# Another order for the weight scale and the first query tiles at the beginning of a fused attention and feed-forward kernel

**Profile.** One profiled execution on the slowest core, in us unless ns is written; L12 is line 12 of the kernel. 1 busy time (PEld: TensorE's weight loads), 2 busy tenths in 40 slices (PEclk: granted clock), 3 DMA queues, 4 the chain that ended last, 5 costly groups with the idle time before them and its releaser, 6 DMA issues.

```text
span 1658.8 us, 38674 instructions
## 1 busy us (share of the span) xinstructions
PE 1619.2 (98%) x11031; PEld 905.2 (55%) x11031; DVE 1347.5 (81%) x5383; ACT 1219.8 (74%) x3492; POOL 1140.1 (69%) x3048
## 2 busy tenths in 40 slices
PE   4998999999999999999999999999999999999999
PEld 2665545555555555555555555555555555544444
DVE  7997888897888888988988888888888888754444
ACT  5787767787888888888888888888888888632222
POOL 5777757877787777777877777778778778522121
PEclk9999999999999999999999999999999999999999
DMA  5532323333433333333334333333433333043333
GB/s 172 105 77 64 77 58 78 75 82 76 78 81 80 84 79 83 84 81 80 85 81 81 84 78 80 81 84 81 82 83 82 81 83 71 21 97 98 97 98 96
DMA packets 292068, 137.48 MB, mean 83 GB/s; under 512 B 255522, under 2 KB 256445, under 8 KB 291856
## 3 DMA queue, kind: packets, MB, share of 16 engines
q1 hardware_dynamic: 288108, 128.19, 35.1%
q10 hardware_dynamic: 3748, 6.82, 1.1%
HBM read 67.16 MB, written 6.55 MB: 44 GB/s over the span
## 4 chain that ended last, share of the span: by engine, by line
PE 87%; DVE 5%; issue 2%; POOL 2%; ACT 2%; DMA 2%; SPq 0%; POOLq 0%; ACTq 0%; DVEq 0%
PE bank L234 22%; PE bank L236 22%; PE bank L235 22%; PE bank L927 5%; PE bank L929 5%; PE bank L863 2%; PE bank L943 1%; DVE scratch L1636 1%; PE bank L973 1%; PE bank L982 1%; PE bank L974 1%; DMA scratch<-scratch 1%; DVE hb L248 1%; PE bank L956 1%; PE bank L958 1%
## 5 line engine op out<-in xcount | busy, mean ns | idle before, releaser
L234 PE MATMUL bank<-wh,scratch 128*128 128x512 f16 (+1 forms) x1656 | 629.4, 380 | 5.1 <-DVE scratch L1636 2.9
L236 PE MATMUL bank<-wh,scratch 128*128 128x512 f16 (+1 forms) x1656 | 629.0, 380 | 0.0
L235 PE MATMUL bank<-wl,scratch 128*128 128x512 f16 (+1 forms) x1656 | 628.9, 380 | 0.0
L1285 ACT ACTIVATE scratch<-bank,rc 128x128 f16<-128x128 f32 (+2 forms) x1456 | 396.2, 383 | 68.9 <-DVE rc L1628 44.4
L1636 DVE SCALAR_TENSOR_TENSOR scratch<-bank,rc,scratch 128x128 f16<-128x128 f32 (+2 forms) x1456 | 389.7, 340 | 43.1 <-ACT scratch L1285 43.1
L248 DVE BATCH_NORM_STATS2 hb<-bank 128x6 f32<-128x128 f32 (+1 forms) x1656 | 345.7, 277 | 13.1 <-PE bank L236 10.7
L236 PEld LDWEIGHTS bank<-wh,scratch 128*128 128x128 f16 (+1 forms) x1656 | 165.4, 100 | 193.3 <-issue 1.7
L234 PEld LDWEIGHTS bank<-wh,scratch 128*128 128x128 f16 (+1 forms) x1656 | 165.2, 100 | 160.2 <-DMA scratch<-scratch 8.2
L235 PEld LDWEIGHTS bank<-wl,scratch 128*128 128x128 f16 (+1 forms) x1656 | 165.4, 100 | 152.3 <-issue 2.3
L663 POOL TENSOR_TENSOR scratch<-xh,scratch 128x512 f16<-128x512 f32 (+1 forms) x182 | 210.5, 1157 | 19.6 <-ACT scratch L1261 19.6
L927 PE MATMUL bank<-scratch 128*128 128x132 f16 (+3 forms) x1616 | 204.5, 220 | 3.5 <-POOL scratch L685 2.4
(11 more groups left out here) (277 smaller groups left out, 2758.2 us busy)
## 6 DMA issues: line engine op xcount, KB each, us to landing
scratch<-in_ctx_dram SPq DMA_DIRECT2D x181, 256.0 KB, 2.9
scratch<-in_x_dram SPq DMA_DIRECT2D x50, 256.0 KB, 2.9
scratch<-scratch SPq DMA_TRANSPOSE x462, 2.4
out_dram<-scratch ACTq DMA_DIRECT2D x25, 256.0 KB, 2.3
qu<-in_L_xattn_w_in_dram SPq DMA_DIRECT2D x4, 512.0 KB, 7.6
qu<-in_L_xattn_w_out_dram SPq DMA_DIRECT2D x1, 2048.0 KB, 11.3
qu<-in_L_ffn_W_dram SPq DMA_DIRECT2D x1, 1024.0 KB
scratch<-scratch SPq DMA_DIRECT2D x24, 32.0 KB, 1.9
```

What stands on the lines that cost most here:

```text
L234: nc.tensor.matmul(bank[0:n, :], hi, w_hi, start=start, stop=False, skip_group_check=True)
L235: nc.tensor.matmul(bank[0:n, :], hi, w_lo, start=False, stop=False, skip_group_check=True)
L236: return nc.tensor.matmul(bank[0:n, :], lo, w_hi, start=False, stop=stop, skip_group_check=True)
L1285: last = nc.scalar.activation(kh[0:n, k, h, 2:RC], bank[0:n, n_h * D:n_h * D + D], ACT.Copy, scale=rc[0:n, k, h:h + 1])
```

**Old kernel.**

| | before |
|---|---|
| time, median of 3 runs | 1657.95 us (1657.55 to 1658.76) |
| the profiled execution | 1660.57 us, its span 1658.8 us |
| PE busy | 1619.2 us (98%) |
| DVE busy | 1347.5 us (81%) |
| ACT busy | 1219.8 us (74%) |
| POOL busy | 1140.1 us (69%) |
| PE in slices 1 and 2 of 40 (41.5 us each) | 4 and 9 tenths |
| PE share of the chain of work that ended last | 87% |

**Task.**

```python
# x (32, 100, 512), ctx (32, 722, 512), 8 heads of 128
def proj(t):                                   # for queries and keys
    return layer_norm(t, ln_g, ln_b) @ w_in.T  # w_in (1024, 512), reshaped by head
f_q, f_k = proj(layernorm(x)), proj(ctx)       # values are the keys' projection
mixed = cw * cosine(f_q, f_k) + vw * cosine * decorr_scale + ww * outer(q_ratio, k_ratio)
# decorr_scale: from the correlation of the centred f_q; cw, vw, ww: a small network on the means
x = x + concat_heads(mixed @ f_k) @ w_out.T + b_out
idx = argmax(log_softmax(logits) - log(-log(u)))
return x + layernorm(x) @ W[idx] + b[idx]
```

**Modification.** Only the beginning (the weights and the first query tiles) and the place of a few small pieces is changed.

- VectorE: the largest gain and bias are found before and between the reductions of the weights. The moments of tile 0 come behind all of those reductions. The scale is made ahead of the first `fold_bias`. The moments and the affine terms of tile 1 come before the second half's folds, those of tile 2 behind all the low weights. Both statistics of tile 0 come before the moments of tile 3.
- GpSimd: the eight products with the gain stand in one row; `query_low` and `query_sum_rows` of tile 0 follow. The five constants made from the scale move here from VectorE.
- ScalarE: five heads lose their last column before the deviation of tile 0 (two before); the rest is reordered too.
- TensorE: two heads are turned ahead of the 128 maxima, and heads 2 and 3 before and behind the spreading of the largest. The first projection of tile 0 stands before the last turns of the second half, and takes each chunk of the weights as its low part is there; before, it waited for all four.
- The choice of the feed-forward matrix, its load and the work on it move one step later.

```diff
--- before.py
+++ after.py
@@ -554,9 +554,9 @@
                     if has(i + XR):
                         sp.wait_ge(q_xhat, i + 1)
                         sp.dma_start(xin[:, i % XR, :], xf[rows(i + XR), :]).then_inc(q_ld[i % XR], 16)
-                    if i == 2:
+                    if i == 3:
                         routed.append(load_routed())
-                    if i == 3:
+                    if i == 4:
                         load_routed_bias(routed[0])
                 over_tiles(0, QT - 1, query_step)
 
@@ -755,9 +755,15 @@
                 for h in range(H):
                     pool.wait_ge(ld_w[h // 2], 16)
                     pool.tensor_tensor(w_g[:, h, :], w_raw[:, h, :], g_bc, ALU.mult).then_inc(w_gain, 1)
-                    if h == H - 3:
-                        query_low(0, 0)
-                        query_sum_rows(0, 0)
+                query_low(0, 0)
+                pool.wait_ge(w_power, 4)
+                alpha = chain(pool, w_alpha)
+                alpha(pool.tensor_scalar(col(INV_A), col(WP), 1.0 / XS, None, ALU.mult))
+                alpha(pool.tensor_tensor(col(INV_A2), col(INV_A), col(INV_A), ALU.mult))
+                alpha(pool.tensor_scalar(col(C_NUM), col(INV_A2), 1.0 / (D - 1), None, ALU.mult))
+                alpha(pool.tensor_scalar(col(C_DENK), col(C_NUM), 0.5, None, ALU.mult))
+                alpha(pool.tensor_scalar(col(C_DENQ), col(C_NUM), 0.5 / QR_SCALE, None, ALU.mult))
+                query_sum_rows(0, 0)
                 query_low(1, 1)
                 pool.wait_ge(w_bias, H)
                 query_sum_rows(1, 1)
@@ -771,8 +777,8 @@
                         query_sum_rows(i + 2, k)
                     else:
                         key_low(i + 2 - QT)
-                    if 3 <= i < 3 + CH:
-                        routed_minus_last((i - 3,))
+                    if 4 <= i < 4 + CH:
+                        routed_minus_last((i - 4,))
                     if 13 <= i < 13 + CH:
                         routed_low((i - 13,))
                 over_tiles(0, QT - 1, query_step)
@@ -850,9 +856,15 @@
                     wait(pe, q_qcl, 2 * i + half - 3)
                     if half == 1:
                         wait(pe, q_hat1, i - 1)
-                    if i == 0:
-                        pe.wait_ge(wt_lo, 4 * half + 4)
                     project(Q_PR[(2 * k + half) % 4], xTh[:, k], xTl[:, k], P, half).then_inc(q_proj, 1)
+
+                def first_query_proj(half):
+                    pe.wait_ge(q_th[0], query_turned(0))
+                    at = slice(half * HW, half * HW + HW)
+                    for c in range(CH):
+                        pe.wait_ge(wt_lo, half * CH + c + 1)
+                        last = split_product(Q_PR[half], P, xTh[:, 0, c, :], xTl[:, 0, c, :], wh[:, c, at], wl[:, c, at], c == 0, c == CH - 1)
+                    last.then_inc(q_proj, 1)
 
                 def query_turn_hat(i, k, half):
 
@@ -990,9 +1002,9 @@
                         last = nc.tensor.transpose(ZT[0:3 * FR, at:at + P], zf[:, s].rearrange("p c b k -> p (c b k)"), ident[:, :])
                     last.then_inc(z_t, 1)
 
-                def turn_weights(half, chunks):
-
-                    for k in range(HH):
+                def turn_weights(half, chunks, heads=range(HH)):
+
+                    for k in heads:
                         if CH - 1 in chunks:
                             pe.wait_ge(w_bias, half * HH + k + 1)
                         pe.wait_ge(w_sub, half * HH + k + 1)
@@ -1030,15 +1042,17 @@
 
                 pe.wait_ge(ident_ready, 2)
                 pe.wait_ge(const_ready, 1)
+                turn_weights(0, range(CH - 1), (0, 1))
                 turn_tops(w_bound, MAX, col(WMAXP), TOPS)
-                turn_weights(0, range(CH - 1))
+                turn_weights(0, range(CH - 1), (2,))
                 spread_top(w_bound, TOP_THERE, cf[0:1, WTOP:WTOP + 1], TOP)
+                turn_weights(0, range(CH - 1), (3,))
                 turn_weights(0, (CH - 1,))
                 turn_weights(1, range(CH - 1))
+                first_query_proj(0)
                 pe.wait_ge(w_power, 1)
                 turn_weights(1, (CH - 1,))
-                query_proj(0, 0, 0)
-                query_proj(0, 0, 1)
+                first_query_proj(1)
 
                 def query_step(i, k):
                     if i == 0:
@@ -1386,30 +1400,26 @@
                     act.wait_ge(w_neg, h + 1)
                     nc.scalar.activation(w_g[:, h, 0:DIM - 1], w_g[:, h, 0:DIM - 1], ACT.Identity, bias=last_col[:, h:h + 1]).then_inc(w_sub, 1)
 
-                less_last(0)
-                less_last(1)
+                for h in range(HH + 1):
+                    less_last(h)
                 query_deviation(0, 0)
-                less_last(2)
+                less_last(HH + 1)
                 query_normalise(0, 0)
                 query_high(0, 0)
-                less_last(3)
-                less_last(4)
                 act.wait_ge(w_power, 4)
                 for n in range(CH - 1):
                     weights_high(n)
-                less_last(5)
+                for h in range(HH + 2, H):
+                    less_last(h)
+                weights_high(CH - 1)
                 query_deviation(1, 1)
-                weights_high(CH - 1)
-                less_last(6)
                 query_normalise(1, 1)
                 query_high(1, 1)
-                less_last(7)
+                for n in range(CH, 2 * CH):
+                    weights_high(n)
                 query_deviation(2, 0)
-                for n in range(CH, 2 * CH - 1):
-                    weights_high(n)
                 query_normalise(2, 0)
                 query_high(2, 0)
-                weights_high(2 * CH - 1)
 
                 def query_step(i, k):
                     if i == 0:
@@ -1739,57 +1749,53 @@
                                            op0=ALU.mult, op1=ALU.add, accum_out=w_g[:, h, DIM - 1:DIM]).then_inc(w_bias, 1)
                     dve.wait_ge(w_bias, h + 1)
 
+                dve.wait_ge(ld_g, 16)
+                link(v.tensor_reduce(cf[0:1, GMAX:GMAX + 1], g_bc[0:1, :], AX.X, ALU.max, apply_absolute_value=True))
                 for n in range(WP2):
                     dve.wait_ge(ld_w[n], 16)
                     last = v.tensor_reduce(w_top[:, n:n + 1], w_raw[:, 2 * n:2 * n + 2, :], AX.XY, ALU.max, apply_absolute_value=True)
-                    if n == 1:
-                        query_moments(0, 0)
+                    if n == 0:
+                        dve.wait_ge(ld_b, 16)
+                        link(v.tensor_reduce(cf[0:1, BMAX:BMAX + 1], b_bc[0:1, :], AX.X, ALU.max, apply_absolute_value=True))
+                        link(v.tensor_scalar(cf[0:1, BMAX:BMAX + 1], cf[0:1, BMAX:BMAX + 1], DIM / XB / 2.0, None, ALU.mult))
+                        link(v.tensor_tensor(cf[0:1, GMAX:GMAX + 1], cf[0:1, GMAX:GMAX + 1], cf[0:1, BMAX:BMAX + 1], ALU.max))
                 link(last)
                 v.tensor_reduce(col(WMAXP), w_top, AX.X, ALU.max).then_inc(w_bound, 1)
-                query_affine(0, 0)
-                dve.wait_ge(ld_g, 16)
-                dve.wait_ge(ld_b, 16)
-                link(v.tensor_reduce(cf[0:1, GMAX:GMAX + 1], g_bc[0:1, :], AX.X, ALU.max, apply_absolute_value=True))
-                link(v.tensor_reduce(cf[0:1, BMAX:BMAX + 1], b_bc[0:1, :], AX.X, ALU.max, apply_absolute_value=True))
-                link(v.tensor_scalar(cf[0:1, BMAX:BMAX + 1], cf[0:1, BMAX:BMAX + 1], DIM / XB / 2.0, None, ALU.mult))
-                link(v.tensor_tensor(cf[0:1, GMAX:GMAX + 1], cf[0:1, GMAX:GMAX + 1], cf[0:1, BMAX:BMAX + 1], ALU.max))
+                query_moments(0, 0)
                 dve.wait_ge(w_bound, TURNED_TOPS)
                 link(v.tensor_reduce(cf[0:1, TMP:TMP + 1], TOPS, AX.X, ALU.max))
                 v.tensor_tensor(cf[0:1, WTOP:WTOP + 1], cf[0:1, GMAX:GMAX + 1], cf[0:1, TMP:TMP + 1], ALU.mult).then_inc(w_bound, 1)
-                fold_bias(0)
+                query_affine(0, 0)
                 dve.wait_ge(w_bound, TOP_SPREAD)
                 power_of_two(v, chain(dve, w_power), col(WMAX), col(WP), col(WS), 1.0, TOP)
-                for h in range(1, HH):
+                for h in range(HH):
                     fold_bias(h)
-                query_moments(1, 1)
                 for n in range(CH):
                     weights_low(n)
-                    if n == 1:
-                        query_affine(1, 1)
-                query_moments(2, 0)
+                    if n == CH - 2:
+                        query_moments(1, 1)
+                query_affine(1, 1)
                 for h in range(HH, H):
                     fold_bias(h)
-                query_affine(2, 0)
                 for n in range(CH, 2 * CH):
                     weights_low(n)
-
-                alpha = chain(dve, w_alpha)
-                alpha(v.tensor_scalar(col(INV_A), col(WP), 1.0 / XS, None, ALU.mult))
```

(40 more changed lines are left out.)

**After the run.** The edit hardly moved the run time (-0.19%).

The changed kernel takes 1655.06 us in the median of 21 runs (1652.98 to 1657.6), the kernel before 1658.42 us in 21 runs beside it (1656.82 to 1660.49). The ratio is 0.9981, with a 95% interval of 0.9975 to 0.9987: 3.2 us less (0.0019 of 1658.42), between 2.2 and 4.1 us; the two medians by themselves lie 3.4 us apart. So it is faster, and by about 0.2%.

The account below looks back on a forecast made before the run. TensorE was taken as the bound behind the first 40 us, its start set by tile 0's statistics: square at about 35.7 us, not 39.62, so 3.9 us earlier, 3.6 us at slow pace, giving 1654.4 us, range 1652.8 to 1656.8 us.

Parts of the forecast that it names:

- What bounds: Behind the first 40 us TensorE is hardly ever idle; the gain is how far its first steady work moves forward.
- The scale: Start-up: scale at about 17.2 us, before 18.96 us; VectorE waits for the deviation behind ScalarE's table load, ending near 15.7 us.
- VectorE's sum: VectorE from scale through folds, tile 1's moments and affine terms, low weights and last moments: tile 0's statistics complete at 35.1 us.
- ScalarE's high part of tile 2: Ahead of tile 0's square: ScalarE still has it in hand at 35.1 us, so it squares at about 35.7 us.
- TensorE's pace in the second projection: Tile 0's second projection: if still at the slow 0.63 us per matmul, the gain is 3.6 us, not 3.9 us.
- nothing later gives this back, except some tenths: After tile 0's square: the gain stays, except some tenths on GpSimd.
- The size of the first gain: At ScalarE's square of tile 0: 3.9 us earlier, or 3.6 us with TensorE slow in the second projection.
- The queue on GpSimd: GpSimd's work on tile 2 now stands before tile 0's variance parts and gives back some tenths.
- The range: Whole kernel's time: 1652.8 to 1656.8 us around the predicted 1654.4 us.
- The nearly even chances of a gain above and below 0.2%: Whole kernel: faster by over 0.2% 0.52, within 0.2% 0.44; slower by over 0.2% had 0.04.

**Why the prediction was right, and where it missed.**

The change makes the kernel faster by 3.2 us (1658.4 to 1655.1 us in the medians), where 3.6 us and 1654.4 us were predicted. The main cause: tile 0 of the queries, on which TensorE's steady work waits, is through its statistics (means and variances by head) 5 us sooner. ScalarE squares them at 34.65 us in place of 39.62 us. Of these 5 us, 1.6 us are lost again before the steady work begins, and 3.37 us stay.

Two parts of the change are shown to be needed for this. With the first half's projection put back behind the last turns of weights, the square came at 38.05 us, and of the 3.37 us won at a load of keys near 226 us 1.03 us were left (1657.1 us beside 1658.8 us before). With the five constants and the choice of the feed-forward matrix put back on VectorE between the low weights and the statistics, the square came at 37.44 us, and 1.01 us were left (1657.0 us). In both the interval of the time reaches the kernel before. The earlier projection alone, in the kernel before, moved the square by 0.14 us, and the ratio was 1.0000. Each part opens the way for the other. In the kernel before, VectorE's list set the first half's statistics (37.64 us), and the second half's waited 0.20 us for TensorE (38.69 us); with TensorE earlier, all wait for VectorE's list (37.80 to 39.45 us). The earlier scale, 17.17 us in place of 18.96 us, brought the low weights forward with the new order of the folds; no run has that part by itself, so its share is not shown.

Point by point:

- **What bounds.** It was said that TensorE is the bound behind the first 40 us and that the gain is what its first steady work moves. Right: 3.37 us won at the start of tile 0's correlation (48.49 to 45.12 us) are still 3.37 us at the load of keys at 226 us, and the time fell by 3.2 us.
- **The scale.** Said: 17.2 us, held up by the table load behind five heads, and not by the maxima. Measured: 17.17 us, but the reason is only half right. The table load ended at 15.59 us (14.31 + 1.28), and the affine terms that wait behind it at 16.34 us; the spreading of the largest weight, which comes from the maxima, ended at 16.39 us. The first step of the scale stands behind the affine terms in VectorE's list, needs the spread value, and started at 16.43 us. So the wait for the maxima ended last, by 0.05 us, and without the table load the scale would have come no earlier. What made that wait long was one product of single values on VectorE, which took 1.03 us beside GpSimd where such a product takes 0.15 us with GpSimd idle; the prediction has no term for it.
- **VectorE's sum.** Said: four folds to 21.2 us, tile 1 to 25.3, four folds to 29, low weights to 32, statistics complete at 35.1 us. Measured: 20.9, 24.9, 28.5, 31.3 and 34.0 us. The terms were too large by 1.1 us together: the first four folds took 3.7 us from the scale on in place of 4.0 us (the costs named for them, three of 0.7 us and one of twice that, add up to 3.5 us), the last four low weights 2.73 us in place of 2.96 us, and what follows them 2.8 us in place of 3.1 us. ScalarE's high part of tile 2 did stand ahead of the square for some 0.6 us, as said.
- **TensorE's pace in the second projection.** Said: perhaps still slow, at a cost of 0.3 us. It was not slow. Thirteen turns ahead of the first projection follow one another from 20.99 us on, and from 24.13 us each matmul took 0.38 us in place of 0.63 us.
- **The step that failed: "nothing later gives this back, except some tenths".** It gave back 1.7 us in the profiled execution (5.00 us won at the first turn of tile 0's hats, its projection scaled by the norms; 3.34 us at the second). The size of the first gain was put at 3.9 or 3.6 us and was 5.0 us, so the two misses nearly cancel, and that the predicted time came so near is in part luck. The prediction did not ask what TensorE does while it waits for the hats: the whole projection of tile 0 and the first half of tile 1 now end earlier than VectorE and ScalarE can follow, so that it idles 2.08 us where it had idled 0.60 us, and its granted clock then was 0.50 from 38 to 41 us. With ten throw-away matmuls in that stretch the clock stayed at 1.00 and the second turn came 0.87 us sooner.
- **How often the clock falls there.** Not in every execution: with one sum on GpSimd moved and the idle 2.08 us left in place, the profiled execution kept its clock. Over the timed executions, 18 of 32 of the two kernels with the idle stretch had a mean granted clock of 0.998 or less, and 4 of 22 of the two kernels with it filled. One low stretch as in the profile takes 0.001 from the mean.
- **The queue on GpSimd.** It was named as good for "some tenths". Hidden under the clock it was the second hold-up, 0.8 us: with the stretch filled and tile 2's sum of rows moved behind the variance parts, the second turn came at 39.92 us in place of 40.75 us. In the time this cannot be told apart (0.9976 in place of 0.9978).
- **The range.** 1652.8 to 1656.8 us holds 1655.06 us. The nearly even chances of a gain above and below 0.2% were fair: 0.19% was measured, with an interval that reaches over both.

Two things stay open. The mean clock of a timed execution does not say where in it the clock was low; a second idle stretch, 2.2 to 2.5 us near 230 us where the tiles change from queries to keys, was followed by a fall in three of eight profiles. And the kernel before lost its clock near 394 us with TensorE busy in the whole stretch before; what brought that on is not known. It makes up 1.8 us of the 5.4 us between the two profiled spans.

**What to carry to other kernels.**

When a start-up is a web of lists on five engines, moving one operation forward gains only up to the next list: here about 1.0 us of 3.4 us was left at a load near 226 us when one of two parts was taken out, and one part alone left nothing. After working out how much sooner the bottleneck engine starts, work out where it will now stand idle, as an engine that is fed too early waits for the others, here for 2.1 us, and for TensorE that wait can be paid a second time in its clock, here with 1.7 us. One profile does not tell how often; look at the mean clock of every timed execution too, and ask whether the profiled one is typical. And look at what two hold-ups hide from each other: the faster one shows only once the slower is gone.

**What the runs showed of the hardware.**

- **The clock after an idle stretch.** With 2.08 us of idle TensorE ahead of the first turn of tile 0's hats, one execution (the changed kernel) had a granted clock of 0.50 from 38 to 41 us and one (the sum of rows moved) had 1.00. With 3.32 and 3.79 us idle, in two other kernels, it fell both times, and behind 2.2 to 2.5 us near 230 us in three of eight profiles. The Trainium skill, in TensorE: Matmul & The Clock Gate, What's actually happening, says "the default state is throttled, and activity releases the throttle"; in the changed kernel, with matmuls one behind the other from 36.85 us on, the clock was back at 1.00 by 43 us, which agrees.
- **The clock can fall with TensorE busy.** In the kernel before the granted clock was 0.50 from 394 to 396 us, and TensorE's busy time was 2.00 of 2 us in that stretch and in each of the five ahead of it (384 to 394 us).
- **The granted clock can miss a slow stretch.** In the kernel before the column reads 1.00 from 31 to 35 us, while the first matmuls there took 0.63 us each, the time that in the changed kernel goes with 0.50. In the kernel with the earlier projection alone, whose TensorE list is the same up to the first projection, it reads 0.50 from 24 to 31 us. The duration of one matmul is the surer reading.
- **VectorE beside GpSimd.** A fold (two inputs of 512 columns from on-chip memory) takes 0.69 us, and 1.5 to 1.8 us when a GpSimd operation of 512 columns runs at the same time. The low weights, with one input from a bank, took 0.7 us each with GpSimd's sum of rows beside them. The Trainium skill, in GPSIMD Engine Reference, 1. Specifications, names contention between GpSimd and VectorE instructions that read two inputs from SBUF; both rows agree. A VectorE product of two operands of one column took 0.15 to 0.16 us with GpSimd idle, and 0.76 to 1.03 us beside GpSimd operations of 512 columns: 1.03 us was the last product ahead of the scale in the changed kernel. Taking five small constants off GpSimd made the kernel's fourth fold slow, as the next GpSimd operation moved up beside it.
